# Merging two head groups before the output projection of a fused attention and expert kernel

### What is the reference?

```python
# x: (2, 1024, 256), 16 heads of 16; 16 experts, 2 per token, plus a shared one
xn = _layernorm(x)
# attention
qkv = xn @ qkv_w.T + qkv_b
scores = einsum('bqhd,bkhd->bhqk', q, k) * scale      # + ALiBi bias, causal
attn = softmax(scores)
out = einsum('bhqk,bkhd->bqhd', attn, v).reshape(b, s, d)
out = out @ out_w.T + out_b
# experts
shared = silu(xn @ shared_gate_w) * (xn @ shared_up_w) @ shared_down_w
routed = sum over e of comb[:, e] * (silu(g_e) * u_e @ experts_down[e])
return x + out + shared + routed
```

### Which lines change?

The values of odd groups go into the upper 16 of each head's 32 rows (the sums' row then lies at the lower rows). After both groups of a pair are divided, VectorE adds the odd group's rows to the even group's, in whose tile the other half is zero, so that one tile holds 8 heads and a projection is two matmuls. The output bias, which had ridden on an otherwise empty row of the projection's weights, is added to `x_sb` by GpSimd ahead of the gathers. All projections of the first sequence now stand among the last group's matmuls, and the last group's sums are spread, inverted and stored in two halves.

```diff
-FINAL = ([("divide", n) for n in range(2 * NG - 2)] + [("project", t) for t in range(QT)]
-         + [("divide", n) for n in range(2 * NG - 2, 2 * NG)] + [("project", t) for t in range(QT, B * QT)])
-BESIDE = 2 * NG - 2 + 3
-SUMS_AT = BESIDE + 1
+DIVIDED = [(g, half) for g in range(NG) for half in range(2)]
+FINAL = ([("divide", x) for x in DIVIDED[:NG]] + [("project", t) for t in range(QT)]
+         + [("divide", x) for x in DIVIDED[NG:-2]])
+BESIDE = len(FINAL)
+for half in range(2):
+    FINAL += [("divide", DIVIDED[half - 2])] + [("project", QT + half * QT // 2 + t) for t in range(QT // 2)]
+MERGED = [x for kind, x in FINAL if kind == "divide" and x[0] % 2]
+SUMS_AT = (NG, 2 * NG, BESIDE + 3)
...
-            for g in range(NG):
-                sp.wait_ge(s_rec, max(0, g - (NG - 3)) + 1)
+            def rows_of_sums(g):
                 for k in range(3):
                     sp.dma_start(inv[HG * k:HG * (k + 1), g, :].rearrange("j (c s) -> j c s", s=HG * S // P),
                                  sums_p[:, k, g, :]).then_inc(s_invd[g], DMA)
...
+            sp.wait_ge(s_rec, 1)
+            for g in range(NG - 2):
+                rows_of_sums(g)
+            sp.wait_ge(s_rec, 2)
+            rows_of_sums(NG - 2)
+            sp.wait_ge(s_rec, 3)
+            rows_of_last_sums(0)
+            sp.wait_ge(s_ev, (NG - 1) * 2 + 3)
+            sp.dma_start(sums[0:P // 2, 0, NG, :], ot[0::32, NG - 1, CH:S].rearrange("j (c s) -> j c s", s=HG * S // P)
+                         ).then_inc(s_sums[3], DMA)
+            sp.wait_ge(s_rec, 4)
+            rows_of_last_sums(1)
             yv = y.rearrange("b (t p) d -> p (b t) d", p=P)
             for t in range(TT):
                 sp.wait_ge(s_inv, FINAL.index(("project", t)) + 1)
...
-                g_.tensor_copy(vg[:, par, :, :, 0:HD],
+                g_.tensor_copy(vg[:, par, :, :, HD * par:HD * (par + 1)],
...
+            for q in range(4):
+                rows = x_sb[:, 4 * q:4 * q + 4, :]
+                g_.tensor_tensor(rows, rows, ob[:, :].unsqueeze(1).broadcast_to([P, 4, D]), ALU.add).then_inc(s_ob, 1)
+            pool.wait_ge(s_ob, 4)
             for n in range(3):
                 gather(n)
...
+                if m == SUMS_AT[0]:
+                    invert(1, NG - 2, NG - 1)
+                if m in SUMS_AT[1:]:
+                    half = SUMS_AT.index(m) - 1
+                    invert(2 + half, NG - 1 + half, NG + half, P // 2)
                 dve.wait_ge(s_fin, m + 1)
                 if kind == "divide":
-                    o = ot[:, n // 2, n % 2 * CH:(n % 2 + 1) * CH]
+                    g, half = n
+                    o = ot[:, g, half * CH:(half + 1) * CH]
                     v.tensor_tensor(o, o, bank(4 + m % 4), ALU.mult).then_inc(s_inv, 1)
+                    if g % 2:
+                        both = ot[:, g - 1, half * CH:(half + 1) * CH]
+                        dve.wait_ge(s_inv, m + 1)
+                        v.tensor_tensor(both, both, o, ALU.add).then_inc(s_merged, 1)
...
-                    if n % QT == 0:
-                        pe.wait_ge(s_inv, FINAL.index(("divide", NG * (n // QT + 1) - 1)) + 1)
-                    for hg in range(H // HG):
-                        ins = te.matmul(bank(4 + m % 4, D), ot[:, n // QT * 4 + hg, n % QT * P:(n % QT + 1) * P],
-                                        wo_t[:, hg, :], start=hg == 0, stop=hg == 3)
+                    pe.wait_ge(s_merged, MERGED.index((n // QT * 4 + 3, n % QT // (QT // 2))) + 1)
+                    for c in range(KC):
+                        ins = te.matmul(bank(4 + m % 4, D), ot[:, n // QT * 4 + 2 * c, n % QT * P:(n % QT + 1) * P],
+                                        wo_t[:, c, :], start=c == 0, stop=c == KC - 1)
```

More of the change, by code:

```diff
@@ L124, in constants @@
     row = np.concatenate([E - e, (e[None, :] < e[:, None]).ravel(), np.tile(P * e, E), np.repeat(np.arange(NT), E)])
-    sel = (np.arange(P)[None, :] // 32 == np.arange(3 * HG)[:, None] % HG).astype(bf)
+    sel = np.stack([(k[None, :] // 32 == np.arange(3 * HG)[:, None] % HG) & (k[None, :] % 32 // HD == par)
+                    for par in range(2)], 1).astype(bf)
     perm = np.zeros((P, P), np.float32)
@@ L134, in constants @@
         "c_coef": np.tile(coef.reshape(N_AUX, 8), (H // 2, 1)),
-        "c_sel": sel,
+        "c_sel": sel.reshape(3 * HG, 2 * P),
         "c_row": row.astype(np.float32),
@@ L151, in build @@
         x_sb = sb("x_sb", [P, TT, D])
-        wo_t = sb("wo_t", [P, H // HG, D])
+        wo_t = sb("wo_t", [P, KC, D])
+        ob = sb("ob", [P, D])
         ident = sb("ident", [P, P])
         cbf = sb("cbf", [P, 5 * P], BF16)
-        sel = sb("sel", [3 * HG, P], BF16)
+        sel = sb("sel", [3 * HG, 2 * P], BF16)
         v_sb = sb("v_sb", [P, NG, QT, HG * HD])
@@ L231, in build @@
                 w_nat = now("w_nat", [P, 6, D])
-                wo_nat = now("wo_nat", [P, KC, H // HG, HG, 32])
+                wo_nat = now("wo_nat", [P, KC, H // HG // 2, HG, 2, HD])
                 pos_t = now("pos_t", [AUXP, 2 * S], BF16)
@@ L239, in build @@
         pt = sb("pt", [P, 4, HG, CH])
-        sums = sb("sums", [P, 3, NG, HG * S // P])
-        sums_p = sb("sums_p", [P, 3, NG, HG * S // P], BF16)
+        sums = sb("sums", [P, 3, NG + 1, HG * S // P])
+        sums_p = sb("sums_p", [P, 3, NG + 1, HG * S // P], BF16)
         inv = sb("inv", [3 * HG, NG, S], BF16)
@@ L330, in build @@
         s_ev = sem("out_evacuated")
-        s_sums = [sem(f"sums_spread{i}") for i in range(3)]
+        s_sums = [sem(f"sums_spread{i}") for i in range(4)]
         s_invs = sem("inversion_step")
         s_rec = sem("sums_inverted")
-        s_invd = [sem(f"inverted_sums_in_rows{g}") for g in range(NG)]
+        s_invd = [sem(f"inverted_sums_in_rows{g}") for g in range(NG - 1)]
+        s_invl = [sem(f"inverted_sums_of_last_half{n}") for n in range(2)]
+        s_ob = sem("out_bias_added")
         s_fin = sem("final_step_ready")
+        s_merged = sem("outputs_of_two_groups_merged")
         s_inv = sem("final_bank_freed")
@@ L398, in _ @@
             sp.dma_start(eb[:, :], ebias.partition_broadcast(P)).then_inc(s_c, DMA)
-            sp.wait_ge(s_zero, 2)
[L400 to L408, removed]
+            for oc in range(KC):
+                for g in range(H // HG):
+                    sp.dma_start(wo_nat[:, oc, g // 2, :, g % 2, :],
+                                 out_w[oc * P:(oc + 1) * P, g * HG * HD:(g + 1) * HG * HD].rearrange(
+                                     "p (j d) -> p j d", d=HD)).then_inc(s_wo, DMA)
+            sp.dma_start(ob[:, :], out_b.partition_broadcast(P)).then_inc(s_wo, DMA)
+            sp.dma_start(wsd[:, :], sd_w).then_inc(s_wo, DMA)
+            sp.wait_ge(s_zero, 2)
             sp.wait_ge(s_c, DMA * N_CONST)
-            sp.wait_ge(s_wo, 4 * DMA)
+            sp.wait_ge(s_wo, 10 * DMA)
             sp.wait_ge(s_ws, 3 * DMA)
@@ L497, in _, with rows_of_last_sums @@
                                  sums_p[:, k, g, :]).then_inc(s_invd[g], DMA)
+            def rows_of_last_sums(half):
+                for k in range(3):
+                    sp.dma_start(inv[HG * k:HG * (k + 1), NG - 1, half * CH:(half + 1) * CH
+                                     ].rearrange("j (c s) -> j c s", s=HG * S // P),
+                                 sums_p[0:P // 2, k, NG - 1 + half, :]).then_inc(s_invl[half], DMA)
+            sp.wait_ge(s_rec, 1)
[10 more added lines that the diff above has]
+            rows_of_last_sums(1)
             yv = y.rearrange("b (t p) d -> p (b t) d", p=P)
@@ L515, in _ @@
             g_.memset(y_out[:, :, :], 0.0).then_inc(s_zero, 1)
-            g_.memset(wo_nat[:, :, :, :, :], 0.0).then_inc(s_zero, 1)
             g_.memset(eps_t[:, :], LN_EPS).then_inc(s_zero, 1)
@@ L522, in _ @@
             link(g_.memset(vg[:, :, :, :, :], 0.0))
-            link(g_.memset(vg[:, :, :, :, HD:HD + 1], 1.0))
+            link(g_.memset(vg[:, 0, :, :, HD:HD + 1], 1.0))
+            link(g_.memset(vg[:, 1, :, :, 0:1], 1.0))
             pool.wait_ge(s_c, DMA * N_CONST)
@@ L596, in spread_sums @@
                 pool.dma_start(sums[:, 0, bass.ds(g, 1), :].rearrange("p g s -> p (g s)"),
-                               ot[HD::32, bass.ds(g, 1), :].rearrange("j g (c s) -> j (g c) s", s=HG * S // P)
-                               ).then_inc(spread, DMA)
+                               ot[(HD, 0)[g % 2]::32, bass.ds(g, 1), :].rearrange("j g (c s) -> j (g c) s",
+                                                                                 s=HG * S // P)).then_inc(spread, DMA)
             copy_next(1)
@@ L604, in _ @@
                 spread_sums(g, s_sums[0])
-            for g in range(NG - 2, NG):
-                spread_sums(g, s_sums[g - (NG - 3)])
+            spread_sums(NG - 2, s_sums[1])
+            pool.wait_ge(s_ev, (NG - 1) * 2 + 2)
+            pool.dma_start(sums[0:P // 2, 0, NG - 1, :],
```

(50 more changed lines are left out.)

### What does the profiler show before the change?

How to read it: one execution, slowest core, us unless ns; L and a number is a source line. 1 busy time by engine, 2 the same in 40 slices (tenths; PEclk the granted TensorE clock), 3 DMA queues, 4 the chain that set the end, 5 groups by cost and what they waited for, 6 DMA issues and landing times.

```text
span 505.1 us, 8711 instructions
## 1 busy us (share of the span) xinstructions
PE 453.7 (90%) x3049; PEld 267.4 (53%) x3050; DVE 324.0 (64%) x610; ACT 249.3 (49%) x567; POOL 147.8 (29%) x175
## 2 busy tenths in 40 slices
PE   3596799729999999969999999999999999999987
PEld 3456688516766667635444444444444444332676
DVE  3869996504756566757857688686875868833232
ACT  2620563003333333317667676676766767667300
POOL 3380777400000000058888878401001010000000
PEclk9799799958999999969999999999999999999999
DMA  8898998975999733241174291621600000010032
GB/s 278 178 405 261 319 325 286 328 145 137 234 235 229 177 125 117 92 148 48 43 138 93 62 167 33 111 40 32 116 3 3 1 5 1 1 15 4 3 95 73
DMA packets 51800, 64.48 MB, mean 128 GB/s; under 512 B 14390, under 2 KB 44986, under 8 KB 50194
## 3 DMA queue, kind: packets, MB, share of 16 engines
q1 hardware_dynamic: 47330, 55.03, 42.2%
q0 software_dynamic: 3328, 8.54, 6.1%
q10 hardware_dynamic: 1104, 0.41, 0.3%
HBM read 37.27 MB, written 27.13 MB: 127 GB/s over the span
## 4 chain that ended last, share of the span: by engine, by line
PE 68%; DVE 10%; DMA 7%; POOL 6%; issue 4%; ACT 3%; SPq 1%; DVEq 0%
PE ps L1245 12%; PE ps L1219 11%; PE ps L1231 10%; PE ps L1144 9%; POOL sorted_tokens L549 6%; PE ps L1265 6%; DVE mx L967 5%; PE ps L1160 5%; PE ps L1234 2%; PE ps L1134 2%; PE ps L1220 2%; PE ps L1040 2%; DMA x_in<-sorted_tokens 2%; PE ps L1173 2%; DMA x_sb<-x 2%
## 5 line engine op out<-in xcount | busy, mean ns | idle before, releaser
L715 ACT ACTIVATE pt<-ps 128x512 f32<-128x512 f32 (+3 forms) x384 | 167.0, 494 | 81.4 <-PE ps L1234 56.5
L967 DVE TENSOR_REDUCE mx<-ps 128x1 f32<-128x384 f32 (+6 forms) x189 | 153.8, 864 | 53.5 <-PE ps L1220 52.6
L1245 PE MATMUL ps<-pt,vg 128*32 128x512 f32 (+3 forms) x768 | 71.9, 492 | 0.0
L572 POOL DMA_INDIRECT yg<-sorted_outputs,slot_i x32 | 32.1, 1004 | 131.7 <-DMA sorted_outputs<-y_out 123.3
L1231 PE MATMUL ps<-qs,ks 111*128 111x512 bf16 (+3 forms) x192 | 56.5, 334 | 3.9 <-DMA qs<-nr 3.2
L1231 PE MATMUL ps<-qk 111*128 111x512 bf16 (+3 forms) x192 | 55.1, 329 | 2.1 <-DMA qk<-nr 0.5
L1144 PE MATMUL ps<-w_gu,hx 128*128 x192 | 54.0, 406 | 2.3 <-ACT hx L678 1.1
L1234 PE MATMUL ps<-cbf 128*128 128x128 bf16 x256 | 52.7, 222 | 0.0
L1219 PE MATMUL ps<-qk 108*128 108x512 bf16 (+3 forms) x192 | 50.2, 328 | 1.8 <-DVE mx L967 1.3
L1220 PE MATMUL ps<-cbf 128*128 128x128 bf16 x224 | 47.5, 224 | 0.0
L932 DVE COPY y_out<-ps 128x256 f32<-128x256 f32 x48 | 20.4, 425 | 35.0 <-PE ps L1160 34.8
(11 more groups left out here) (169 smaller groups left out, 664.4 us busy)
## 6 DMA issues: line engine op xcount, KB each, us to landing
sorted_tokens<-y_out SPq DMA_DIRECT2D x12, 512.0 KB, 5.0
qk_parts<-parts SPq DMA_DIRECT2D x16, 384.0 KB, 3.5
x_in<-sorted_tokens SPq DMA_DIRECT2D x48, 128.0 KB, 4.3
sorted_outputs<-y_out SPq DMA_DIRECT2D x48, 128.0 KB, 2.3
qk<-qk_parts SPq DMA_DIRECT2D x8, 384.0 KB
w_gu<-e_gu SPq DMA_DIRECT2D x1, 2816.0 KB, 14.2
x_sb<-x SPq DMA_DIRECT2D x4, 512.0 KB, 8.5
w_dn<-e_dn SPq DMA_DIRECT2D x1, 2048.0 KB, 8.2
```

Source lines behind the costliest of these rows:

```text
L572: g_.indirect_dma_start(out=yg[:, n % 4, :], out_offset=None, in_=ysd, in_offset=bass.IndirectOffsetOnAxis(ap=slot_i[:, k, t:t + 1], axis= ...
L715: sc.activation(pt[:, s % 4, j, lo:CH], bank(n % 3)[:, lo:CH], ACT.Exp).then_inc(s_exp, 1)
L967: last = v.reduce_max(dst, src, axis=AX.X)
L1245: ins = te.matmul(ps[32 * j:32 * j + 32, OUT_BANK * CH + lo:(OUT_BANK + 1) * CH], vg[:, par, kb, j, :], pt[:, s % 4, j, lo:CH], start=kb = ...
```

### How long did it take before?

| | |
|---|---|
| median of 3 runs | 507.34 us |
| profiled execution: time, span | 506.92 us, 505.1 us |
| granted TensorE clock, mean | 0.963 |
| PE busy (matmul) | 453.7 us, 90% |
| DVE (VectorE) busy | 324.0 us, 64% |
| ACT (ScalarE) busy | 249.3 us, 49% |
| POOL (GpSimd) busy | 147.8 us, 29% |
| slice from 215 to 227 us: PE busy, granted clock | 6 tenths, 6 tenths |
| slices from 404 to 480 us: PE busy, granted clock | 9 tenths, 9 tenths in each |
| projections, line 1265 | 128 matmuls, 28.3 us |

### What was predicted before the run?

TensorE was taken to set the time at the end, and GpSimd's additions to delay it at group 3: -13.4 + 10 + 1 = -2.4 us, so 505.0 us, range 498.5 to 509.5.

### Did it help?

Run time went up by 0.97%.

The changed kernel takes 512.49 us (median of 10 runs, 511.25 to 514.11) against 507.39 us before (10 runs): ratio 1.0097, 95% interval [1.0079, 1.0116]. It is about 1% slower, where 505.0 us and at most 509.5 us were forecast.

What follows compares the result with a forecast made beforehand.

Steps and rivals of the forecast that it cites:

- additions that nobody waits for: GpSimd's four bias additions ahead of the gathers: were they hidden after all, the time would be near 494 us.
- GpSimd's additions delay group 3, 10 us lost, and 1 us for the clock.: Bias additions ahead of the gathers take 10 to 11 us, delaying group 3's copy; TensorE loses 10 us, plus 1 for clock.
- The end gains 30.7 - 15.5 - 1.8 = 13.4 us.: Old tail of 30.7 us becomes a 15.5 us chain, with 1.8 us added inside the last group: 13.4 us gained.
- Eight projections inside the last group, 3.5 us; two old ones, 1.76.: Inside the last group, eight two-matmul projections (3.5 us) replace two old ones of 1.76 us: 1.8 us added.
- Behind the last values a chain of 15.5 us.: Serial chain after the last values, from evacuation through inversion, small stores, four projections and last store: 15.5 us.
- The other side: both pauses lower the clock, 509.5 us.: Clock falls in the new pause and tail; last projections take twice as long, 4 to 5 us more; slower 0.30.

### Why was the prediction wrong?

The cause of the slower time: the four bias additions stand on GpSimd's path to the copy of group 3's values, which TensorE waits for, and cost 8.2 us between 218 and 331 us. The rest of the change gains less than that, 4.7 us net over the last group and the end (the remaining 0.8 us of the 4.2 by which the profiled span grew lie elsewhere). With the additions moved into a stretch where GpSimd is idle the kernel took 504.8 us instead of 512.5 us; with the additions alone put into the old kernel, it took 519.3 us instead of 507.4.

The prediction had this cost, and somewhat too high; the step that failed is the gain at the end, put at 13.4 us and measured at 4.7. Its own figure for additions that nobody waits for was near 494 us, and with them moved the kernel took 504.8.

- *GpSimd's additions delay group 3, 10 us lost, and 1 us for the clock.* The mechanism was right, and the size somewhat high: 6.9 us at group 3's first scores, and 1.3 us more by the evacuation behind them, at a granted clock of 0.63. The additions took 9.3 us in all where 10 to 11 was estimated, and GpSimd made up 1.5 us in the gathers. The delay came in two portions that the prediction hadn't told apart: 4.1 us arrived already at group 0, where a cast and a subtraction of VectorE took 2.09 and 2.33 us, ending with GpSimd's additions. Moving the additions to 260 us took the first portion away (0.21 and 0.28 us again) and the kernel still took 514.4 us: the first portion only made the second smaller. So the order of GpSimd's program is the cause.
- The page "SBUF — State Buffer" of the Trainium skill, section "Who interferes with whom", says that GpSimd shares a port pair with VectorE, as an exclusive lock for a whole instruction, that a cast whose operands meet certain conditions can take the pair, and that a VectorE operation with two SBUF inputs contends with a GpSimd one that reads SBUF. The trace agrees: the cast and the subtraction lasted until 220.70 and 223.07 us, the ends of two additions, while two reductions from PSUM that followed under the third took 1.27 us, against 1.33 before.
- *The end gains 30.7 - 15.5 - 1.8 = 13.4 us.* This step failed, by two of its terms, which follow: the last group became 3.3 us longer (27.15 to 30.46 us) and the end 8.05 us shorter (30.66 to 22.61 us), 4.7 us net.
- *Eight projections inside the last group, 3.5 us; two old ones, 1.76.* The count was read wrongly. Eight records of 0.22 us were one old projection and not two, because each matmul of 128x256 f32 leaves two records. A new projection costs 0.88 us at full clock and not 0.44. So the eight cost about 7 us less the 1.76 of the old one, 5.3 us, of which 3.3 reached the time. About 1 us of the difference is that three of the divisions, some 0.3 us each, were no longer issued within that group; where the other 1 us went isn't shown.
- *Behind the last values a chain of 15.5 us.* It measured 22.6 us. The inversion was put 3.5 us behind the last evacuation and came after 8.4: VectorE still had four divisions (three left over, and one of the last group) and two merges to do, so the first projections began 4.4 us behind the evacuation, and in VectorE's order the inversion stood behind the additions of two of them. Moving it ahead of those two brought 2.7 us (504.8 to 502.1 us). The last four projections were put at 1.8 us and took 5.4, double for the records (3.5), and the rest for the most part because TensorE got a granted clock of 0.71 there after its pauses. Inversion and the small stores took 4.3 us where 5.6 was put, selection, product and merge 2.0 for 1.8, addition and store 2.6 for 2.8.
- *The other side: both pauses lower the clock, 509.5 us.* That did happen, as 0.63 behind the wait at group 3 and 0.68 and 0.71 in the two runs of projections at the end. The end varied with it: with the same program for the end, but the additions elsewhere, it took 23.6 and 24.0 us, at a clock of 0.57 and 0.52 over the first run. The pauses explain part of the miss; the mis-sized projections and the late inversion are the larger part: of the 8.7 us by which the gain fell short, 1.5 and 1.7 us lie in the projections inside the last group and behind it, and 4.9 us in the wait for the inversion.

The rows of the view of busy time by stretches that carry the clock, for the two runs of projections in the changed kernel (the granted clock is the third figure from the end):

```profile
491.00:496.40 5.40, 5.34 (x16) 4.16 (x16) 1.96 (x8) 0.00 (x0) 0.00 (x0) 0.68 0.00 0
...
501.30:507.00 5.70, 5.34 (x16) 4.14 (x16) 1.57 (x4) 0.00 (x0) 0.00 (x0) 0.71 0.64 212
```

### What carries over to other kernels?

Work put on a lightly used engine (29% busy here) can cost nearly its full length (8.2 of 9.3 us) if it stands ahead of something on that engine's program that the engine which sets the time waits for; look at the slack of each later product, which was about 0.6 us here, and at the idle stretches in which the same work is nearly free (0.5 us here). Before a row's duration is multiplied by a count, check the count against the program and against the period of the consumer: VectorE's addition came once in 1.73 us, which was one projection and not two. When work behind the last step is shortened, go through each in-order engine and see what stands in front of the now critical link; two places in VectorE's order were worth 2.7 us.

### What did the runs show of the hardware?

A VectorE cast of 32x128 and a subtraction of two SBUF operands took 2.09 and 2.33 us, instead of 0.21 and 0.28, while GpSimd added 128x1024 rows in SBUF; each ended with one of GpSimd's additions. After TensorE waited 3.66 us for the copy, the granted clock was 0.63 over the next 4.6 us, between its two levels of 1.2 and 2.4 GHz (0.5 and 1.0); with the additions alone in the old kernel TensorE waited 6.2 us, and the clock was still at 0.50, the lower level, from 331.4 to 335.0 us. A longer wait didn't always go with a longer time at the lower level: with the additions amid the gathers TensorE waited 8.58 us, and the clock was at 0.92 from 331.4 to 335.0 us, 3.0 us behind the first scores, where with the additions alone it was still at 0.50 from 1.0 to 4.6 us behind them.
